# Two warming matmuls instead of three at each of the last five waits of the first search

## The chip, the core and the metric

The kernel runs on one core of a Trainium2 chip. The metric is device time in microseconds (us), the median of several runs; lower is better. The times shown here are those of the core itself, from one launch of the whole program.

## What is computed

Two gated steps follow one another on `x`, four batches of 256 rows by 256 columns, all in float32.

```python
def _L0_xattn_ref(h, adj_raw, Wq, Wk, gamma_raw):      # h = ctx_512, adj_raw = layernorm(x)
    Q = (h @ Wq.T).reshape(b, n, H, d).transpose(0, 2, 1, 3)
    K = (h @ Wk.T).reshape(b, n, H, d).transpose(0, 2, 1, 3)
    sim = jnp.einsum('bhnd,bhmd->bnm', Q, K) / (jnp.sqrt(jnp.float32(d)) * H)
    k = max(1, int(n * TOP_K_RATIO))                    # 76 of 256
    threshold = jax.lax.top_k(sim, k)[0][:, :, -1:]
    A_learned = jax.nn.sigmoid(sim) * (sim >= threshold)
    A_learned = (A_learned + jnp.swapaxes(A_learned, -1, -2)) * 0.5
    return (1.0 - gamma) * adj_raw + gamma * A_learned

x = x + jnp.tanh(g_xattn[0]) * _L0_xattn_ref(ctx_512, _layernorm(x), Wq, Wk, gamma_raw)
x = x + jnp.tanh(g_ffn[0]) * _L0_ffn_ref(_layernorm(x), ...)   # 8 experts, top 2, and a shared expert
```

The second step sends every row through eight experts of width 176 and a shared expert of width 704 (silu of a gate times an up projection, then a down projection), weights the experts by a router, and adds everything to `x`.

## The kernel before, in words

The program is written by hand: each engine has its own list of instructions, in the order of the code, and semaphores tie the lists together. Nothing is scheduled by a tool, so TensorE does its work exactly in the order in which the code issues it.

**The search.** For each batch of 256 rows the 76th largest similarity of each row is wanted. VectorE finds it in ten rounds (`ROUNDS`). A round takes the eight largest values of each row (MAX8) and then overwrites them (MATCH_REPLACE8), each for the two halves of 128 rows; every one of these instructions raises the semaphore `topk_step` by one, so a round raises it by four. In the tenth round, `first_adjacency`, each half has its MAX8 (L747) and then an instruction that compares the scores with the threshold and multiplies by the sigmoid (L732, it writes `adj`), which raises `adj_done`.

**What follows the first search.** TensorE adds, in `first_x2`, the base, `adj` and its transpose in PSUM. `straight(r)` (L361) adds `adj[r]` and `turned(c, r)` (L357) adds a transposed tile. It waits for `adj_done` 1, does `straight(0)`, `turned(0, 0)` and `turned(0, 1)`, waits for `adj_done` 2, does `turned(1, 0)`, with which the first half of the new `x` is whole (`x2_ready` 1), and then the second half. VectorE takes the statistics of each half (L754, L756, L758), GpSimd raises the variance to the power -0.5 (L967), VectorE normalises (L762 and L767, it writes `y`), TensorE transposes `y` (L375, L380), ScalarE and VectorE split it in a high and a low part, and with these the first gate and up projections (L446) of the first batch can start. GpSimd splits the weights in two parts (L979); its fifth and sixth piece wait until `y` is done (L1006).

**The rest.** From there 36 steps (`NSLOT`, nine for each of four batches) run through `gate_up` and `down`. The searches, statistics and transposes of the later batches lie between these steps.

**Warming matmuls.** At several places TensorE is given matmuls whose result nobody reads, bf16, 128 by 128 by 512, made from constants, by `keep_warm`. Their number at each place stands in the constants of L70. The place in question stands between `first_base` (L350), which needs the first search's inputs only, and `first_x2`. `WARM_ROUND` is their number at each of five waits, for `topk_step` 28, 30, 32, 34 and 36: the first is reached when seven rounds are over, the last when nine are.

```python
first_base()
for half_round in range(2 * (ROUNDS - 3), 2 * (ROUNDS - 1) + 1):
    pe.wait_ge(topk_step, 2 * half_round)
    keep_warm(WARM_ROUND)
first_x2()
keep_warm(WARM_STATS)
first_transpose_y()
```

Of the kernel before, what the change touches and what calls it, by code (L numbers as in the profile page):

```python
# [66 lines left out]
QUIET = 4  # L67


WARM_LOAD, WARM_COPY, WARM_CTX, WARM_QK, WARM_SIM, WARM_ROUND, WARM_STATS, WARM_Y = 6, 1, 5, 2, 2, 3, 6, 1  # L70


GU = [n for n, (what, _) in enumerate(PIECES) if what == "gu"]
# [1006 lines left out]
```

## Time and profile before

| | us |
|---|---|
| Median of three runs | 174.56 |
| Lowest, highest | 174.37, 175.37 |
| The profiled execution, its own time | 174.5 |
| Its span, from the first instruction to the last | 172.7 |
| TensorE busy in it (97% of the span) | 167.6 |
| VectorE busy in it (77%) | 133.4 |
| GpSimd busy in it (49%) | 84.6 |
| ScalarE busy in it (43%) | 75.1 |

How to read the rows further down. PE is TensorE's matmul part, PEld its weight loads, which can run beside matmuls, DVE is VectorE, ACT ScalarE, POOL GpSimd. A row of a timeline has the start in us from the span's start, the time from there to the end of the last instruction in the row, engine, line, operation, what it writes and reads, the shapes, and how many instructions are merged in it; in brackets stands the idle time before it and who ended that. A row of the chain of work that ended last has the start and length of a piece of that chain. A row of the windows has the stretch and its length, then the busy us and the count of instructions of PE, PEld, DVE, ACT and POOL, the granted TensorE clock as a share of full, the share of the DMA engines and GB/s. A row for one line has the least, median and greatest duration in ns. Matmuls overlap: the record of one is longer than the distance to the next. A float32 matmul leaves two records, a transpose one.

### The profile page before, as it was taken

The numbers are of one execution on the slowest core, as the hardware profiler recorded it, in microseconds if no ns is written. First come the engines' busy times: TensorE is split into PE (matmuls) and PEld (weight loads), VectorE is DVE, ScalarE is ACT, GpSimd is POOL, SyncE is SP. The second block draws the span as 40 slices with busy tenths as digits, with TensorE's granted clock in tenths as the row PEclk, the third lists the DMA queues.
The fourth block names the chain that finished last, engine by engine and source line by source line (L and its number), as shares of the span: only waits on it lengthen the run. The fifth ranks groups of instructions, "written<-read, shape, count | busy, mean of one in ns | idle before, by whom it ended". The sixth has DMA issues, their size and how long they took to land.

```text
span 172.7 us, 3666 instructions
## 1 busy us (share of the span) xinstructions
PE 167.6 (97%) x1346; PEld 155.2 (90%) x1346; DVE 133.4 (77%) x441; ACT 75.1 (43%) x140; POOL 84.6 (49%) x92
## 2 busy tenths in 40 slices
PE   8799999999999999999999999999999999999993
PEld 3335559999999999999999999999999999999992
DVE  2899889999989797999978897999778712433552
ACT  3589435894554352512352635322524324223330
POOL 2659749999999232712243424432353134233231
PEclk9999999999999999999999999999999999999999
DMA  4996634443000000111000000210000002010001
GB/s 135 310 403 242 223 112 115 132 128 88 0 2 8 0 0 4 19 11 64 1 2 0 4 0 1 33 61 0 4 2 0 4 0 32 12 53 0 0 4 61
DMA packets 4882, 9.79 MB, mean 57 GB/s; under 512 B 480, under 2 KB 3120, under 8 KB 4864
## 3 DMA queue, kind: packets, MB, share of 16 engines
q1 hardware_dynamic: 4816, 9.47, 18.4%
q8 instruction: 11, 0.18, 0.4%
q0 software_dynamic: 48, 0.08, 0.2%
q14 instruction: 7, 0.06, 0.1%
HBM read 7.98 MB, written 1.05 MB: 52 GB/s over the span
## 4 chain that ended last, share of the span: by engine, by line
PE 92%; DMA 3%; DVE 1%; SPq 1%; issue 0%; DVEq 0%; ACT 0%
PE gate L446 28%; PE up L446 25%; PE down L477 8%; PE down L479 8%; PE down L485 8%; DMA qk_sb<-qk_in 3%; PE gate L510 3%; PE misc L411 1%; PE up L510 1%; PE misc L409 1%; PE gate L331 1%; PE misc L394 1%; PE misc L386 1%; PE sim_ps L485 1%; PE sim_ps L477 1%; PE sim_ps L479 1%
## 5 line engine op out<-in xcount | busy, mean ns | idle before, releaser
L985 POOL TENSOR_TENSOR h_lo<-h,h_hi 128x512 fp32r<-128x512 f32 (+1 forms) x36 | 42.1, 1169 | 71.5 <-ACT h_hi L642 68.2
L642 ACT ACTIVATE h_hi<-h 128x512 fp32r<-128x512 f32 (+1 forms) x32 | 19.4, 605 | 39.6 <-DVE h L860 34.2
L446 PE MATMUL gate<-yT_hi,w_hi 128*128 128x256 f32 x136 | 35.7, 286 | 0.1
L446 PE MATMUL gate<-yT_hi,w_lo 128*128 128x256 f32 x136 | 34.6, 278 | 0.0
L446 PE MATMUL up<-yT_hi,w_hi 128*128 128x256 f32 x128 | 32.4, 277 | 0.0
L446 PE MATMUL up<-yT_hi,w_lo 128*128 128x256 f32 x128 | 32.4, 277 | 0.0
L979 POOL TENSOR_TENSOR w_lo<-raw,w_hi 128x1024 fp32r<-128x1024 f32 (+1 forms) x13 | 29.9, 2311 | 2.9 <-ACT w_hi L550 2.1
L477 PE MATMUL down<-w_hi,h_hi 128*128 128x256 f32 x125 | 31.2, 280 | 0.0
L479 PE MATMUL down<-w_lo,h_hi 128*128 128x256 f32 x125 | 30.9, 278 | 0.0
L856 DVE TENSOR_TENSOR h<-gate,c_sb 128x512 f32<-128x512 f32 (+1 forms) x24 | 15.4, 641 | 14.7 <-ACT gate L624 14.6
L446 PE MATMUL gate<-yT_lo,w_hi 128*128 128x256 f32 x136 | 26.8, 277 | 0.0
L720 DVE MAX8 top<-work 128x8 f32<-128x256 f32 x70 | 26.1, 415 | 0.2
L446 PEld LDWEIGHTS gate<-yT_hi,w_hi 128*128 128x128 f32 x136 | 25.6, 189 | 0.5 <-issue 0.3
L724 DVE MATCH_REPLACE8 work<-top,work 128x256 f32<-128x256 f32 x64 | 25.8, 410 | 0.0
L446 PEld LDWEIGHTS gate<-yT_hi,w_lo 128*128 128x128 f32 x136 | 25.6, 188 | 0.0
L446 PE MATMUL up<-yT_lo,w_hi 128*128 128x256 f32 x128 | 25.2, 277 | 0.0
L446 PEld LDWEIGHTS up<-yT_hi,w_lo 128*128 128x128 f32 x128 | 24.1, 188 | 0.0
L446 PEld LDWEIGHTS up<-yT_hi,w_hi 128*128 128x128 f32 x128 | 24.0, 188 | 0.0
L624 ACT ACTIVATE gate<-gate 128x512 f32<-128x512 f32 (+1 forms) x24 | 13.1, 546 | 24.5 <-PE up L446 24.4
L479 PEld LDWEIGHTS down<-w_lo,h_hi 128*128 128x128 f32 x125 | 23.5, 188 | 0.0
L477 PEld LDWEIGHTS down<-w_hi,h_hi 128*128 128x128 f32 x125 | 23.5, 188 | 0.0
L446 PEld LDWEIGHTS gate<-yT_lo,w_hi 128*128 128x128 f32 x136 | 20.7, 188 | 0.0
(158 smaller groups left out, 271.7 us busy)
## 6 DMA issues: line engine op xcount, KB each, us to landing
raw<-wpack SPq DMA_DIRECT2D x12, 512.0 KB, 4.4
xs<-x SPq DMA_DIRECT2D x4, 256.0 KB, 6.8
out<-xs SPq DMA_DIRECT2D x8, 128.0 KB, 1.8
c_sb<-cT SPq DMA_DIRECT2D x4, 128.0 KB
raw<-wpack SPq DMA_DIRECT2D x1, 256.0 KB, 2.6
qk_sb<-qk_in SPq DMA_DIRECT2D x1, 192.0 KB, 5.7
qk_sb<-qk_in SPq DMA_DIRECT2D x1, 96.0 KB, 2.6
const_sb<-const POOLq DMA_DIRECT2D x1, 80.0 KB, 3.4
```

The source lines that it names most:

```text
L446: last = pe.matmul(banks[half][s % 2][:, q * NTOK:(q + 1) * NTOK], w[:, wk], y_part[:, g, k * NTOK:(k + 1) * NTOK], start=(y_part is yT_hi ...
L477: pe.matmul(rows_of_sum(r), h_hi[:, s % 3, rows(q, r)], w_hi[:, at:at + D], start=m in (0, C_SLOT) and q == 0 and new_bank, stop=False, sk ...
L479: return pe.matmul(rows_of_sum(r), h_hi[:, s % 3, rows(q, r)], w_lo[:, at:at + D], start=False, stop=chunks[q] == CHUNKS, skip_group_check ...
L485: return pe.matmul(rows_of_sum(r), h_lo[:, s % 3, rows(q, r)], w_hi[:, at:at + D], start=False, stop=m == SLOTS - 1, skip_group_check=True)
L510: pe.matmul(ps[:, :], ones[:, 0:P], ones, start=True, stop=True)
L624: act.activation(gate_ps[s % 2][:, 0:cols], gate_ps[s % 2][:, 0:cols], ACT.Silu).then_inc(silu_done, 1)
L642: act.activation(h_hi[:, s % 3, 0:cols], h32[:, s % 2, 0:cols], ACT.Copy).then_inc(hhi_done, 1)
L720: dve.max(top8[:, r, :], source(k, r)).then_inc(topk_step, 1)
L724: dve.match_replace(work[:, r, :], top8[:, r, :], source(k, r), -BIG).then_inc(topk_step, 1)
L856: dve.tensor_tensor(h, gate_ps[s % 2][:, 0:cols].rearrange("p (q n) -> p q n", n=NTOK), c_sb[:, g % 2, None, :].to_broadcast([P, cols // N ...
L979: pool.tensor_tensor(w_lo[:, cols], raw[:, n % RING, 0:w], w_hi[:, cols].bitcast(F32), ALU.subtract).then_inc(wlo_done, 1)
L985: pool.tensor_tensor(h_lo[:, s % 3, 0:cols], h32[:, s % 2, 0:cols], h_hi[:, s % 3, 0:cols].bitcast(F32), ALU.subtract).then_inc(hlo_done, 1)
```

## The change

One constant: `WARM_ROUND` goes from 3 to 2. At each of the five waits two warming matmuls are issued in place of three, ten in place of fifteen. The waits stay.

```diff
-WARM_LOAD, WARM_COPY, WARM_CTX, WARM_QK, WARM_SIM, WARM_ROUND, WARM_STATS, WARM_Y = 6, 1, 5, 2, 2, 3, 6, 1
+WARM_LOAD, WARM_COPY, WARM_CTX, WARM_QK, WARM_SIM, WARM_ROUND, WARM_STATS, WARM_Y = 6, 1, 5, 2, 2, 2, 6, 1
```

On TensorE, between the base (L350) and the first use of `adj` (L361), the list of instructions reads as follows before, with the semaphores that each waits for:

```order
L350 MATMUL sim_ps<-base,const_sb 128x256
L510 MATMUL gate<-const-bfloat16-1.0 128x512 [waits topk_step]
L510 MATMUL gate<-const-bfloat16-1.0 128x512 x2
L510 MATMUL gate<-const-bfloat16-1.0 128x512 [waits topk_step]
L510 MATMUL gate<-const-bfloat16-1.0 128x512 x2
...
L361 MATMUL gate<-adj,const_sb 128x256 [waits adj_done,sim_copied]
```

and in the changed kernel:

```order
L350 MATMUL sim_ps<-base,const_sb 128x256
L510 MATMUL gate<-const-bfloat16-1.0 128x512 [waits topk_step]
L510 MATMUL gate<-const-bfloat16-1.0 128x512
L510 MATMUL gate<-const-bfloat16-1.0 128x512 [waits topk_step]
L510 MATMUL gate<-const-bfloat16-1.0 128x512
...
L361 MATMUL gate<-adj,const_sb 128x256 [waits adj_done,sim_copied]
```

One matmul is gone after each of the five waits, nothing else moved on TensorE, and the lists of VectorE, ScalarE, GpSimd and the DMA queue are the same.

## Rows read from the trace of the kernel before

**Rows 1.** The page's span, busy shares, and engines of the chain that ended last.
```profile
span 172.7 us, 3666 instructions
PE 167.6 (97%) x1346; PEld 155.2 (90%) x1346; DVE 133.4 (77%) x441; ACT 75.1 (43%) x140; POOL 84.6 (49%) x92
...
PE 92%; DMA 3%; DVE 1%; SPq 1%; issue 0%; DVEq 0%; ACT 0%
```

**Rows 2.** Pieces of that chain around the first use of `adj`.
```profile
17.49 3.28 PE gate L510 x15
20.77 0.43 PE gate L361 x2
...
21.64 0.24 PE gate L357 x2
21.90 0.45 DVE st L754
```

**Rows 3.** Timeline of PE from the warming matmuls to the transposes of `y`.
```profile
17.32 3.44 PE L510 MATMUL gate<-const-bfloat16-1.0 128*128 128x512 bf16 x15
20.61 0.59 PE L361 MATMUL gate<-adj,const_sb 128*128 128x256 f32 x2
...
21.48 0.39 PE L357 MATMUL gate<-const_sb,adj 128*128 128x128 f32 x2
...
22.36 1.47 PE L510 MATMUL gate<-const-bfloat16-1.0 128*128 128x512 bf16 x6
24.03 0.44 PE L375 MATMUL misc<-const_sb,y 128*128 128x128 f32 x2 [0.20 <-DVE y L762]
```

**Rows 4.** Timeline of DVE: the search's last rounds, then statistics and the first `y`.
```profile
16.26 0.74 DVE L720 MAX8 top<-work 128x8 f32<-128x256 f32 x2
...
17.37 0.41 DVE L724 MATCH_REPLACE8 work<-top,work 128x256 f32<-128x256 f32 x1
17.70 0.75 DVE L720 MAX8 top<-work 128x8 f32<-128x256 f32 x2
...
18.81 0.41 DVE L724 MATCH_REPLACE8 work<-top,work 128x256 f32<-128x256 f32 x1
...
19.60 0.48 DVE L732 SCALAR_TENSOR_TENSOR adj<-misc,top,th 128x256 f32<-128x256 f32 x1
...
20.45 0.48 DVE L732 SCALAR_TENSOR_TENSOR adj<-down,top,th 128x256 f32<-128x256 f32 x1
21.90 0.43 DVE L754 BATCH_NORM_STATS2 st<-gate 128x6 f32<-128x256 f32 x1 [0.97 <-PE gate L357]
...
23.43 0.54 DVE L762 TENSOR_SCALAR y<-gate,mv,rs 128x256 f32<-128x256 f32 x1
```

**Rows 5.** Timeline of PEld: the loads ahead of L361 and L375.
```profile
20.39 0.41 PEld L361 LDWEIGHTS gate<-adj,const_sb 128*128 128x128 f32 x2
...
24.02 0.20 PEld L375 LDWEIGHTS misc<-const_sb,y 128*128 128x128 f32 x2 [0.69 <-DVE y L762]
```

**Rows 6.** Durations of the matmuls of line 375.
```profile
L375 PE MATMUL misc<-const_sb,y x2: 272/300/328, 24.0 to 24.2; 128*128 128x128 f32 x2
```

**Rows 7.** Windows of the first and the last stretch after the first search.
```profile
25.50:62.00 36.50, 36.50 (x318) 36.35 (x318) 34.23 (x115) 21.41 (x38) 32.71 (x26) 1.00 0.21 56
...
134.00:169.50 35.50, 35.50 (x311) 35.46 (x311) 14.11 (x38) 11.34 (x22) 10.99 (x10) 1.00 0.06 13
```

**Rows 8.** Timeline of POOL: the weight pieces that wait for `y`.
```profile
24.97 4.73 POOL L979 TENSOR_TENSOR w_lo<-raw,w_hi 128x1024 fp32r<-128x1024 f32 x2 [0.84 <-DVE y L767]
```

**Rows 9.** Timeline of PE near the start of the program.
```profile
0.76 2.72 PE L510 MATMUL gate<-const-bfloat16-1.0 128*128 128x512 bf16 x6 [0.76 <-PEq L1074]
...
6.15 1.25 PE L510 MATMUL up<-const-bfloat16-1.0 128*128 128x512 bf16 x5
8.26 0.70 PE L331 MATMUL gate<-qk_sb 64*128 64x256 f32 x2 [0.86 <-DMA qk_sb<-qk_in]
```

**Rows 10.** The window in which most of that gap lies.
```profile
7.00:8.00 1.00, 0.40 (x2) 0.00 (x0) 1.00 (x5) 0.97 (x2) 0.81 (x4) 1.00 0.97 286
```

## The prediction

> **What bounds the kernel now.** I read the page first. Its span is 172.7 us, and the chain of work that ended last is TensorE for 92% of it [rows 1]. The reader should take from this that a microsecond at which TensorE starts earlier is worth something only where TensorE is then not stopped by someone else. So the second view is the chain piece by piece, around the place of the change. There the fifteen warming matmuls themselves are a piece of it: they stand in the chain from 17.49 to 20.77, the first use of `adj` follows with no gap, and VectorE's statistics follow that at 21.90 [rows 2]. VectorE had stood idle for 0.97 us before these statistics, waiting for TensorE [rows 4]. That is the sign that work nobody reads is holding up work that somebody waits for.
>
> The third view is the timelines of the two engines side by side. TensorE begins the fifteen at 17.32 and they run without a break to 20.76 [rows 3]. If five waits lay between them, breaks should be seen, so I compare with VectorE. The five waits ask for `topk_step` 28, 30, 32, 34 and 36. A round raises it by four; the round whose MAX8 pair starts at 16.26 is the eighth, so 28 stood before 16.26, 30 comes with the end of that pair at 16.26 + 0.74 = 17.00, 32 with the replacement that ends at 17.37 + 0.41 = 17.78, 34 with the pair that ends at 17.70 + 0.75 = 18.45, and 36 with the replacement that ends at 18.81 + 0.41 = 19.22 [rows 4]. The groups of three start at 17.32, 17.98, 18.63, 19.29 and 19.94 (three times the spacing below). Each starts after its semaphore: 28 and 30 are passed before, 32 is 0.85 us early, 34 0.84 and 36 0.72. None of the five waits is a wait; TensorE came late to all of them and then lags behind the search. `adj` for the first half is there at 19.60 + 0.48 = 20.08 [rows 4], and L361 starts at 20.61 [rows 3].
>
> **What the change removes.** One warming matmul costs its distance to the next, not its record. The six of L510 and the fifteen give it: the records of a row span 3.44 us for fifteen, one record is 0.38, so (3.44 - 0.38) / 14 = 0.219 us [rows 3]. Five of them are 5 x 0.219 = 1.09 us of TensorE's time. How much of it is on the path is set by what is late next.
>
> Step by step, with two in each group, from the same start of 17.32: first group at 17.32, second at 17.76, third at 18.20 (32 stood at 17.78, no wait), fourth at 18.63 (34 stood at 18.45, no wait). The fifth would start at 19.07, but 36 stands only at 19.22, and an engine goes on about 0.05 us after its releaser: VectorE's `y` ends at 23.43 + 0.54 = 23.97 and TensorE's load starts at 24.02 [rows 4, 5]. So the fifth group starts at 19.27 and has issued its two by 19.27 + 2 x 0.219 = 19.71. Now TensorE is ahead of VectorE. It stops for `adj` until 20.08 + 0.05 = 20.13. What is late next is therefore the search itself, and of 1.09 us only 20.61 - 20.13 = 0.48 can be saved.
>
> **What the stop adds.** While warming matmuls are in flight the weights of L361 are loaded beside them, at 20.39, ahead of its matmul at 20.61 [rows 5, 3]. After the change nothing is in flight, and the load begins only at 20.13. No row of before shows L361 so, but the transposes of `y` start from a stop. Their load starts at 24.02 and their first matmul at 24.03 [rows 5, 3], so the load doesn't stand in front in full; the first matmul has 328 ns where the second has 272 [rows 6], so the restart costs 0.01 + 0.06 = 0.07 us. The bounds: 0 if L361's load can be hidden, since its stationary side is the constant identity, and 0.19 if a whole load stands ahead (half of the two-load row at 20.39, 0.41 us, is about 0.20) [rows 5]. I take 0.07, the row that is the nearest: same engine, same kind of releaser, same clock. This leaves 0.48 - 0.07 = **0.41 us**, between 0.29 and 0.48.
>
> The Trainium skill speaks on this in "TensorE: Matmul & The Clock Gate", section "Architectural detail: the array is 16× 32×32, not 1× 128×128": a matmul can begin before its weight load is over. By that rule the trace agrees: the transposes' first matmul starts 0.01 us after its load. The sum by the rule is the 0.41 above; with a load that has to be over first it would be 0.29.
>
> **Does the saving stay?** The second half of `adj` is ready at 20.45 + 0.48 = 20.93, so it can be used from 20.98 [rows 4]. `turned(1, 0)`, its first user, started 21.48 - 20.61 = 0.87 us after L361 [rows 3]. Moved up by 0.41 it would start at 21.07; its load goes about 0.1 us earlier, 20.97. That is level with 20.98, so this second wait takes 0.01 us at most of the 0.41. More than 0.42 could not be saved here in any case, which closes the upper bound of 0.48 too. The statistics then start at about 21.49, and VectorE's idle time before them falls from 0.97 to about 0.56. From there VectorE, GpSimd's power, VectorE's `y` and the transposes follow one another without anything fixed in time: TensorE's six matmuls that end at 22.36 + 1.47 = 23.83 move up with it, and the gap of 0.20 before L375 stays [rows 3]. GpSimd's next pieces of weights, which would be the danger, are released by `y` itself at 24.97, and so move up too [rows 8]. After that TensorE is busy for 36.50 of 36.50 us and for 35.50 of 35.50 in the last batch [rows 7], so an earlier start is an earlier end.
>
> Sum for the profiled execution: 174.5 - 0.41 = 174.1 us, span 172.7 - 0.4 = 172.3. The median of the runs stands 0.06 above the profiled execution, so 174.56 - 0.41 = 174.15.
>
> **Rivals.** *The gain is absorbed.* Something between `y` and the 36 steps is not released by the search and becomes the bound: a transfer, or a weight piece that comes at its own time. For it: GpSimd is busy for 32.71 of 36.50 us in the first batch [rows 7]. Against it: its chain hangs on `y` [rows 8]. It would give 174.56, no change.
>
> *The clock falls (slower).* Its place is the stretch from 19.7 to the transposes of `y`. At the very start of the program six warming matmuls take (2.72 - 0.63) / 5 = 0.42 us each, with 0.63 for one record, and at 6.15 five take (1.25 - 0.38) / 4 = 0.22 [rows 9]; these distances are the levels of 1.2 and 2.4 GHz for 512 columns. The page's granted clock reads 1.00 in both, so here I go by distances. The change makes a gap of 20.13 - 19.71 = 0.42 us and one of 0.20 at 19.07. If TensorE fell to the lower level at that place, the four steps from L361 to the end of `turned(1, 0)`, 21.88 - 20.77 = 1.11 us in the chain [rows 2], would take 1.1 more, and then the six warming matmuls, with what stands ahead of them, would reach past the first `y`: (22.36 - 20.61) = 1.75 us at half speed from 20.2 ends at 23.7, six at 0.22 to 0.42 end at 25.0 to 26.2, where the transposes stood at 24.03. That is 1.0 to 2.2 us slower, 175.6 to 176.8, about 176.1. It decides as soon as gaps of this size are enough. Against it: TensorE had a gap of 0.86 us before 8.26, in a window in which it was busy for 0.40 of 1.00 us, and the granted clock there is 1.00 [rows 9, 10]; the fifteen that follow later run at 0.219. The Trainium skill's page "TensorE: Matmul & The Clock Gate", section "HAM oscillation — how this bites in real kernels", speaks against the change: long idle gaps between bursts bring the half rate back. By that rule the time would be this rival's; the trace so far shows only that 0.86 us was not long enough.
>
> *The whole removed time is saved*, 174.56 - 1.09 = 173.47. This needs `adj` at 19.5, where the timeline has it at 20.08 [rows 4]. It could only be if the semaphore stood much earlier than the record's end. *The change does nothing*: the warming matmuls would have to be off the path. They are on it [rows 2], and TensorE's list of instructions holds ten in place of fifteen.
>
> **How the numbers follow.** The forecast (0.3 to 0.5 us gained) has 0.78, absorbed or next to nothing 0.12, the clock 0.05, the full saving 0.05. The range must also take in how the runs scatter: before, from 174.37 to 175.37 around 174.56. The forecast alone, with such a scatter, is 173.8 to 174.7; the absorbed case reaches to 174.9. I give 173.7 to 174.9. A change of 0.5%, about what a measurement of this kernel can tell from no change, is 0.87 us. The forecast of 0.41 (0.24%) and the absorbed case lie inside it. Faster by more: the full saving and a lucky median, 0.08. Slower by more: the clock, with some scatter, 0.07. The same: 0.85.
>
> **What would show it.** On TensorE: ten L510 in place of fifteen between L350 and L361, a short break before the ninth, then an idle time before L361 that VectorE's L732 ends, L361 at about 20.14 to 20.2, L357's third at 21.07, statistics at 21.49, the first transposes at 23.6, and the first L446 0.4 us before its old 25.41, with everything later moved by the same. Wrong would be: a distance of 0.4 us between warming matmuls after 20 (the clock), an L361 that starts well after 20.3 (the restart), or an L446 that starts 0.4 us earlier while the end of the span does not (absorbed).

## The result, and the profile after

| | us |
|---|---|
| Before, median of 22 runs (lowest) | 174.76 (174.37) |
| After, median of 22 runs (lowest) | 174.31 (173.79) |
| Ratio, 95% interval | 0.9962, 0.9947 to 0.9976 |
| Profiled execution after, its own time; its span | 174.1; 172.3 |

The ratio is a gain of 0.66 us, with an interval from 0.42 to 0.93. Faster, but by less than the 0.87 us that were called the bound of what can be told. The forecast was 0.41 us, just under the interval's lower end. Some executions of most kernels here, the one before too, take 3 to 9 us more, with TensorE at its lower level from about 11 to 24 us in the two of them that were profiled; the ratios leave them out, and the medians in the table, which differ by 0.45 us, do not.

The page of the changed kernel, for [rows 1]: the chain that ended last had TensorE and, for 3%, a DMA in it; now it has VectorE for 10%, and the search's two lines are named.

```profile
span 172.3 us, 3656 instructions
...
PE 87%; DVE 10%; issue 1%; DVEq 0%; ACT 0%
```

The chain piece by piece, for [rows 2]. Where 3.28 us of warming matmuls stood, the search's last rounds stand, and then `adj`:

```profile
18.20 0.46 DVE work L724 x2
...
18.90 0.43 DVE top L747
...
19.35 0.50 DVE adj L732
19.85 0.14 issue
19.98 0.67 PE gate L361 x2
...
21.10 0.24 PE gate L357 x2
...
21.36 0.44 DVE st L754
```

TensorE's timeline after, for [rows 3]:

```profile
17.27 2.39 PE L510 MATMUL gate<-const-bfloat16-1.0 128*128 128x512 bf16 x10
19.98 0.67 PE L361 MATMUL gate<-adj,const_sb 128*128 128x256 f32 x2 [0.33 <-DVE adj L732]
20.49 0.38 PE L357 MATMUL gate<-const_sb,adj 128*128 128x128 f32 x2
...
23.49 0.44 PE L375 MATMUL misc<-const_sb,y 128*128 128x128 f32 x2 [0.20 <-DVE y L762]
...
24.87 0.36 PE L446 MATMUL gate<-yT_hi,w_hi 128*128 128x256 f32 x1
```

VectorE's timeline after, for [rows 4]:

```profile
19.35 0.48 DVE L732 SCALAR_TENSOR_TENSOR adj<-misc,top,th 128x256 f32<-128x256 f32 x1
...
20.21 0.48 DVE L732 SCALAR_TENSOR_TENSOR adj<-down,top,th 128x256 f32<-128x256 f32 x1
21.36 0.43 DVE L754 BATCH_NORM_STATS2 st<-gate 128x6 f32<-128x256 f32 x1 [0.67 <-PE gate L357]
```

TensorE's weight loads after, for [rows 5]:

```profile
19.04 0.12 PEld L510 LDWEIGHTS gate<-const-bfloat16-1.0 128*128 128x128 bf16 x2 [0.36 <-DVE work L724]
19.95 0.30 PEld L361 LDWEIGHTS gate<-adj,const_sb 128*128 128x128 f32 x2 [0.80 <-issue]
...
20.83 0.30 PEld L357 LDWEIGHTS gate<-const_sb,adj 128*128 128x128 f32 x2
```

The last of these rows is the load of `turned(1, 0)`. In the kernel before it reads:

```profile
21.37 0.30 PEld L357 LDWEIGHTS gate<-const_sb,adj 128*128 128x128 f32 x2
```

Read together: the fifth group now waits for the search (load at 19.04, released by L724), and L361 waits for L732. That is what was forecast. The sizes are not quite right. Against the search, the first L357 stood 21.04 - 20.08 = 0.96 us behind the end of L732 before, and stands 20.49 - 19.83 = 0.66 behind it now: 0.30 saved, where the working has 0.41. The same is left further down: the first L446 stood 25.41 - 20.08 = 5.33 us behind it and stands 24.87 - 19.83 = 5.04 behind it, 0.29 less. Against TensorE's own start of the warming matmuls it stood at 21.04 - 17.32 = 3.72 and stands at 20.49 - 17.27 = 3.22: 0.50 saved. The two differ because the search was 0.25 us earlier in this execution (19.83 for 20.08) and TensorE only 0.05. The first L446 is 25.41 - 24.87 = 0.54 us earlier, the span 0.4 shorter. The long stretch behind moved with it. Its windows, for [rows 7]:

```profile
25.10:61.60 36.50, 36.50 (x318) 36.35 (x317) 34.07 (x114) 21.24 (x37) 32.56 (x26) 1.00 0.20 56
...
133.60:169.10 35.50, 35.50 (x311) 35.46 (x311) 14.10 (x38) 11.35 (x22) 10.99 (x10) 1.00 0.06 13
```

TensorE is full again in both, so what was gained ahead of L446 was not given back.

### The profile page after: what moved, and what is told of

Same layout as the page of the kernel before. It is cut to its first block, busy times and chain, and to the rows that moved or that the text cites. A ratio compares the mean times of both kernels' runs of the same rounds, so it can differ in the third digit from the quotient of the medians.

```text
span 172.3 us, 3656 instructions
## 1 busy us (share of the span) xinstructions
PE 166.7 (97%) x1341; PEld 154.7 (90%) x1341; DVE 133.3 (77%) x441; ACT 75.3 (44%) x140; POOL 84.7 (49%) x92
## 3 DMA queue, kind: packets, MB, share of 16 engines
HBM read 7.98 MB, written 1.05 MB: 52 GB/s over the span
## 4 chain that ended last, share of the span: by engine, by line
PE 87%; DVE 10%; issue 1%; DVEq 0%; ACT 0%
PE gate L446 28%; PE up L446 26%; PE down L477 8%; PE down L479 8%; PE down L485 8%; DVE work L724 4%; DVE top L720 3%; PE gate L510 2%; PE misc L411 1%; PE misc L409 1%; PE misc L394 1%; PE misc L386 1%; PE sim_ps L485 1%; PE sim_ps L479 1%; PE sim_ps L477 1%; PE up L331 1%
## 5 line engine op out<-in xcount | busy, mean ns | idle before, releaser
L446 PE MATMUL gate<-yT_hi,w_hi 128*128 128x256 f32 x136 | 35.7, 286 | 0.1
L446 PE MATMUL gate<-yT_hi,w_lo 128*128 128x256 f32 x136 | 34.6, 278 | 0.0
L446 PE MATMUL up<-yT_hi,w_hi 128*128 128x256 f32 x128 | 32.5, 277 | 0.0
L446 PE MATMUL up<-yT_hi,w_lo 128*128 128x256 f32 x128 | 32.5, 277 | 0.0
L446 PE MATMUL gate<-yT_lo,w_hi 128*128 128x256 f32 x136 | 26.8, 278 | 0.0
L720 DVE MAX8 top<-work 128x8 f32<-128x256 f32 x70 | 26.1, 415 | 0.2
L446 PEld LDWEIGHTS gate<-yT_hi,w_hi 128*128 128x128 f32 x136 | 25.6, 189 | 0.5 <-issue 0.3
L724 DVE MATCH_REPLACE8 work<-top,work 128x256 f32<-128x256 f32 x64 | 25.7, 409 | 0.0
L446 PEld LDWEIGHTS gate<-yT_hi,w_lo 128*128 128x128 f32 x136 | 25.6, 188 | 0.0
L446 PE MATMUL up<-yT_lo,w_hi 128*128 128x256 f32 x128 | 25.2, 278 | 0.0
L446 PEld LDWEIGHTS up<-yT_hi,w_lo 128*128 128x128 f32 x128 | 24.1, 188 | 0.0
L446 PEld LDWEIGHTS up<-yT_hi,w_hi 128*128 128x128 f32 x128 | 24.0, 188 | 0.0
L446 PEld LDWEIGHTS gate<-yT_lo,w_hi 128*128 128x128 f32 x136 | 20.7, 188 | 0.0
```

The source lines that it names most:

```text
L446: last = pe.matmul(banks[half][s % 2][:, q * NTOK:(q + 1) * NTOK], w[:, wk], y_part[:, g, k * NTOK:(k + 1) * NTOK], start=(y_part is yT_hi ...
L720: dve.max(top8[:, r, :], source(k, r)).then_inc(topk_step, 1)
L724: dve.match_replace(work[:, r, :], top8[:, r, :], source(k, r), -BIG).then_inc(topk_step, 1)
```

## The experiments

The theory: in the kernel before, TensorE is behind the search, so its warming matmuls are on the path; taken away, the search is the bound. The main rivals: each matmul is worth its own time; the place in the search matters; the gain is general; the clock falls; the stop has a price that can be avoided. What the text calls "behind the search" is the distance to the end of the first L732, when the first half of `adj` is there. All ratios are to the kernel before, on the same chip.

**e1: four at each wait.**

```diff
-WARM_LOAD, WARM_COPY, WARM_CTX, WARM_QK, WARM_SIM, WARM_ROUND, WARM_STATS, WARM_Y = 6, 1, 5, 2, 2, 3, 6, 1
+WARM_LOAD, WARM_COPY, WARM_CTX, WARM_QK, WARM_SIM, WARM_ROUND, WARM_STATS, WARM_Y = 6, 1, 5, 2, 2, 4, 6, 1
```

> Four warming matmuls at each of the five waits, twenty in all (the kernel before has fifteen, the change ten). Path theory (the warming matmuls of the kernel before run back to back and end after `adj` is ready, so every further one is on the path at its distance of 0.219 us): 1.09 us slower than before, ratio 1.006; L361 stands 0.219 x 20 = 4.4 us after the first of them, with no idle time ahead of it. Rival (what changed with the change is not the place in the path but something general, such as load or scatter of the runs): within 0.3 us of before.

Measured: 1.0055, 1.0031 to 1.0080, or 0.96 us slower (0.54 to 1.40).

```profile
17.78 4.54 PE L510 MATMUL gate<-const-bfloat16-1.0 128*128 128x512 bf16 x20
22.15 0.59 PE L361 MATMUL gate<-adj,const_sb 128*128 128x256 f32 x2
...
20.08 0.48 DVE L732 SCALAR_TENSOR_TENSOR adj<-misc,top,th 128x256 f32<-128x256 f32 x1
```

L361 stands 22.15 - 17.78 = 4.37 us behind the first of the twenty, with no idle time, and 1.59 us behind the end of L732. In this direction every warming matmul is on the path, at 0.219 us.

**e2: one at each wait.**

```diff
-WARM_LOAD, WARM_COPY, WARM_CTX, WARM_QK, WARM_SIM, WARM_ROUND, WARM_STATS, WARM_Y = 6, 1, 5, 2, 2, 3, 6, 1
+WARM_LOAD, WARM_COPY, WARM_CTX, WARM_QK, WARM_SIM, WARM_ROUND, WARM_STATS, WARM_Y = 6, 1, 5, 2, 2, 1, 6, 1
```

> One warming matmul at each of the five waits. Path theory (with ten the search is already what is late, so a further five buy nothing): the same time as the change, 0.4 to 0.7 us under before, with about 0.3 to 0.4 us of idle time ahead of L361 or a little more. Rival (each removed matmul is worth its 0.219 us): 1.09 us under the change, 1.5 or more under before. Clock rival: more gaps bring the lower level, warming matmuls 0.42 us apart after 20 us, 1 to 2 us slower.

Measured: 0.9972, 0.9950 to 0.9993, or 0.49 us under before. Ten fewer are worth no more than five fewer, so the rival of 0.219 us for each, 1.5 us or more in all, is outside the interval (0.12 to 0.87).

```profile
18.75 0.39 PE L510 MATMUL gate<-const-bfloat16-1.0 128*128 128x512 bf16 x1 [0.39 <-DVE work L724]
19.70 0.67 PE L361 MATMUL gate<-adj,const_sb 128*128 128x256 f32 x2 [0.55 <-DVE adj L732]
20.20 0.39 PE L357 MATMUL gate<-const_sb,adj 128*128 128x128 f32 x2
...
19.06 0.48 DVE L732 SCALAR_TENSOR_TENSOR adj<-misc,top,th 128x256 f32<-128x256 f32 x1
```

L357 is 20.20 - 19.54 = 0.66 us behind the search, to the hundredth as in the change; only the idle time grew.

**e3 and e9: none at the waits.**

```diff
-WARM_LOAD, WARM_COPY, WARM_CTX, WARM_QK, WARM_SIM, WARM_ROUND, WARM_STATS, WARM_Y = 6, 1, 5, 2, 2, 3, 6, 1
+WARM_LOAD, WARM_COPY, WARM_CTX, WARM_QK, WARM_SIM, WARM_ROUND, WARM_STATS, WARM_Y = 6, 1, 5, 2, 2, 0, 6, 1
```

> No warming matmul at the five waits, so TensorE stands idle from about 17.3 to 20.1 us. Path theory alone: as the change, 0.4 to 0.7 us under before. Clock rival: after a gap of 2.8 us TensorE falls to the lower level, the matmuls from L361 to the first L446 are up to twice as far apart, and the time is 1 to 2 us over the change, so slower than before.

Measured in e3: 1.0006, 0.9964 to 1.0047. No gain shows; the interval, from 0.63 us faster to 0.82 slower, is too wide to say more. The executions fell in two groups by the mean granted clock of their span, which asked for a profile of one of them.

> No warming matmul at the five waits, looked at again for a profile: of the eight undisturbed executions before, four had a mean granted clock of 0.998 to 1.000 and 173.9 to 174.3 us, four had 0.980 to 0.990 and 175.1 to 176.5. Clock theory: the gap of 2.8 us ahead of L361 lets TensorE fall to the lower level in about half of the executions; where it does, a stretch between 20 and 26 us has a granted clock of about 0.5 and the first L446 stands 1 to 2.5 us later. Rival: the lower clock lies elsewhere, ahead of the search or in the 36 steps.

Measured in e9: 0.9997, 0.9965 to 1.0029. In nine executions the clock was 0.999 or 1.000 in four, which took 174.16 to 174.45 us, and 0.980 to 0.990 in five, which took 174.70 to 176.65. The profile is one of the latter. Its timeline of TensorE, the row of VectorE that releases it, and two of its windows (the granted clock is the third number from the end):

```profile
19.84 0.67 PE L361 MATMUL gate<-adj,const_sb 128*128 128x256 f32 x2 [2.23 <-DVE adj L732]
...
21.01 0.99 PE L361 MATMUL sim_ps<-adj,const_sb 128*128 128x256 f32 x2
...
25.81 0.36 PE L446 MATMUL gate<-yT_hi,w_hi 128*128 128x256 f32 x1 [0.35 <-ACT yT_hi L603]
```
```profile
19.21 0.48 DVE L732 SCALAR_TENSOR_TENSOR adj<-misc,top,th 128x256 f32<-128x256 f32 x1
```
```profile
18.00:20.00 2.00, 0.16 (x1) 0.19 (x2) 1.97 (x8) 1.53 (x2) 2.00 (x2) 1.00 0.67 186
...
22.00:24.00 2.00, 1.78 (x7) 0.82 (x7) 1.29 (x6) 0.21 (x1) 1.13 (x2) 0.50 0.64 223
```

TensorE stands idle for 2.23 us, resumes at full level, and is granted 0.50 from 22 to 24, the level of 1.2 GHz. From the end of L732 to the first L446 it takes 25.81 - 19.69 = 6.12 us, in the change 24.87 - 19.83 = 5.04: a price of 1.08 us there. At the start of the last pair of L898, 150.11 us behind the end of L732 here and 149.35 in the change, 0.76 us of it is left. The clock rival of the prediction is real and at the place it was given. Its size was put too high for this execution: against the kernel before, the first L446 is 6.12 - 5.33 = 0.79 us later, where the rival had 1.0 to 2.2. The nine executions of e3 and e9 with a clock of 0.980 to 0.990 took 174.70 to 176.65 us, with a median of 175.47. And it did not come with ten warming matmuls or with five (e2), but with none, in about half of the executions.

**e4: three fewer, elsewhere.** The waits keep their three.

```diff
-WARM_LOAD, WARM_COPY, WARM_CTX, WARM_QK, WARM_SIM, WARM_ROUND, WARM_STATS, WARM_Y = 6, 1, 5, 2, 2, 3, 6, 1
+WARM_LOAD, WARM_COPY, WARM_CTX, WARM_QK, WARM_SIM, WARM_ROUND, WARM_STATS, WARM_Y = 6, 1, 5, 2, 1, 3, 6, 1
```

> Three warming matmuls at each of the five waits as before, but one instead of two after each similarity (three fewer, all ahead of L350). Path theory: TensorE is late as a whole, so three fewer anywhere ahead of `adj` make it reach L361 0.66 us earlier, where `adj` has it wait; the gain is that of the change, 0.4 to 0.7 us. Rival (it matters that they are taken at the waits of the search): no gain.

Measured: 0.9972, 0.9950 to 0.9995, or 0.49 us under before, as in e2. The same gain without a touch on the five waits. In the timeline of weight loads the groups of three now wait for the search, and L361 too, whose load stands 0.12 us behind the end of L732 at 20.39:

```profile
18.81 0.33 PEld L510 LDWEIGHTS gate<-const-bfloat16-1.0 128*128 128x128 bf16 x3 [0.33 <-DVE top L720]
19.59 0.33 PEld L510 LDWEIGHTS gate<-const-bfloat16-1.0 128*128 128x128 bf16 x3 [0.45 <-DVE work L724]
20.51 0.30 PEld L361 LDWEIGHTS gate<-adj,const_sb 128*128 128x128 f32 x2 [0.59 <-issue]
```

It is not where in the search the matmuls stand, but how much TensorE has to do ahead of `adj`.

**e5, e6 and e10: a longer search.** One VectorE instruction that nobody reads, ahead of the first round.

```diff
+        spare = sb("spare", [P, 512])
...
             x_stats(0)
+            dve.memset(spare[:, :], 0.0)
             topk_rounds(0, 0, ROUNDS - 1)
```

In the kernel before:

> The kernel before with one more VectorE instruction ahead of the first search, a memset of a spare tile, 128 by 512, 0.4 to 0.6 us, that nobody reads. Path theory: `adj` is ready that much later, which TensorE's lag of 0.48 us hides; 0 to 0.2 us slower than before. Rival (the search is on the path already before the change): 0.4 to 0.6 us slower.

Measured: 1.0002, 0.9981 to 1.0022, from 0.33 us faster to 0.38 slower. The rival's 0.4 to 0.6 us is excluded, if barely. In the profile TensorE is still late, with no idle time ahead of the old L361, which is 20.58 - 20.10 = 0.48 us behind the search (line numbers are one higher from L204 on, two from L908):

```profile
20.58 0.59 PE L362 MATMUL gate<-adj,const_sb 128*128 128x256 f32 x2
...
19.62 0.48 DVE L733 SCALAR_TENSOR_TENSOR adj<-misc,top,th 128x256 f32<-128x256 f32 x1
```

So the search of the kernel before has room. How much the memset took of it is not as certain as its 0.48 us look, for the reason that e10 shows below.

In the changed kernel:

> The changed kernel with the same memset ahead of the first search. Path theory: with ten warming matmuls the search is what is late, so the whole 0.4 to 0.6 us is added, and the gain of the change is gone: the time is that of before. Rival (the search is not on the path of the changed kernel either): as the change, 0.4 to 0.7 us under before.

Measured in e6: 0.9982, 0.9965 to 0.9999, between what the two theories expect. The same kernel once more, for its profile:

> The changed kernel with the memset of 0.48 us ahead of the first search, again, for an undisturbed profile. Path theory: the first MAX8 starts 0.48 us later against the copy of kT than without it, and everything up to L446 keeps its distance to the search: `adj` to L357 0.66 us, as in the change. Its time is 0.3 to 0.5 us over the change, 0 to 0.4 us under before. Rival: L361 doesn't wait for `adj` although it comes later.

Measured in e10: 0.9976, 0.9960 to 0.9992. By time, these two don't settle it: the time of before, expected first, lies just outside both intervals; 0 to 0.4 us under it, expected then, does not, but the rise over the change (e8: 0.9975) doesn't show. The profile of e10 says why the memset is a weaker probe than planned. VectorE and TensorE:

```profile
5.99 0.48 DVE L908 MEMSET spare<- 128x512 f32 x1
6.49 0.43 DVE L721 MAX8 top<-misc 128x8 f32<-128x256 f32 x1
...
19.94 0.48 DVE L733 SCALAR_TENSOR_TENSOR adj<-misc,top,th 128x256 f32<-128x256 f32 x1
```
```profile
20.57 0.67 PE L362 MATMUL gate<-adj,const_sb 128*128 128x256 f32 x2 [0.34 <-DVE adj L733]
21.07 0.39 PE L358 MATMUL gate<-const_sb,adj 128*128 128x128 f32 x2
```

L358, the old L357, is again 21.07 - 20.42 = 0.65 us behind the search: in this execution the search is the bound, as the theory has it. But in some executions VectorE waits for the first similarity anyway, and the memset then fills a wait. In e11 this wait is 0.47 us:

```profile
6.33 0.43 DVE L720 MAX8 top<-misc 128x8 f32<-128x256 f32 x1 [0.47 <-PE misc L341]
```

From the start of kT's copy to the first MAX8 there are 1.33 to 1.51 us in six profiles without the memset, 1.78 to 1.80 in three (e1, e4, e11), and 1.85 to 1.96 in the three with it. So in executions like those three, a third of nine, the memset costs about 0.1 us and not 0.48. On the mean of the nine that would still be (6 x 0.48 + 3 x 0.1) / 9 = 0.35 us, an estimate, and neither ratio shows it. Why so little of the longer search shows in the time stays open.

**e7: the stop bridged.** One at each of four waits, four at the fifth.

```diff
-                keep_warm(WARM_ROUND)
+                keep_warm(4 if half_round == 2 * (ROUNDS - 1) else 1)
```

> One warming matmul at each of the first four waits and four at the fifth (eight in all), so that TensorE is still warm and has a matmul in flight when `adj` comes. Restart theory (a load and a matmul from a stop cost about 0.07 us more than behind a running matmul, and the wait itself another 0.07): no idle time ahead of L361, L357 follows 0.43 us after it in place of 0.51, and the first L446 stands about 0.1 us earlier against the search than in the change, so 0.5 to 0.8 us under before. Rival (the restart costs nothing): L446 stands where it does in the change.

Measured: 0.9954, 0.9921 to 0.9987, whose interval holds the ratio of the change. The profile decides:

```profile
19.33 1.04 PE L510 MATMUL gate<-const-bfloat16-1.0 128*128 128x512 bf16 x4 [0.39 <-DVE work L724]
20.27 0.67 PE L361 MATMUL gate<-adj,const_sb 128*128 128x256 f32 x2
20.78 0.38 PE L357 MATMUL gate<-const_sb,adj 128*128 128x128 f32 x2
...
20.24 0.30 PEld L361 LDWEIGHTS gate<-adj,const_sb 128*128 128x128 f32 x2 [0.37 <-issue]
19.64 0.48 DVE L732 SCALAR_TENSOR_TENSOR adj<-misc,top,th 128x256 f32<-128x256 f32 x1
```

There is no idle time ahead of L361, and still the load starts 20.24 - 20.12 = 0.12 us behind `adj`, the records are 0.67 long and L357 stands 20.78 - 20.12 = 0.66 behind the search. My expectation was wrong. The price isn't that of a stopped engine: it is paid in every profile in which L361's load itself has to wait for `adj`, with matmuls running ahead or not.

**e8 and e11: both kernels once more.**

> The changed kernel again, beside the others on the same chip. Path theory: 0.4 to 0.7 us under before; L361 waits for `adj`, and the gain differs from profile to profile by how late TensorE was in the kernel before.

Measured in e8: 0.9975, 0.9956 to 0.9995, or 0.44 us. L361 waits 0.32 us for L732 in its profile, and L357 is 20.60 - 19.95 = 0.65 behind the search.

> The kernel before once more, for a second profile of it. Phase theory (TensorE's arrival hangs on the transfer of the context, the search on the first transfer and the first similarity, and they move against each other from execution to execution): L361 again with no idle time ahead of it, but its distance to the end of L732 is another than 0.53 us, between 0.2 and 1.1. Rival: the distance is 0.5 us again, so the kernel's gain has to be found elsewhere.

The profile of e11, 174.99 us:

```profile
20.97 0.59 PE L361 MATMUL gate<-adj,const_sb 128*128 128x256 f32 x2
21.40 0.38 PE L357 MATMUL gate<-const_sb,adj 128*128 128x128 f32 x2
...
19.87 0.48 DVE L732 SCALAR_TENSOR_TENSOR adj<-misc,top,th 128x256 f32<-128x256 f32 x1
```

L361 is 20.97 - 20.35 = 0.62 us behind the search here (0.53 before), L357 1.05 (0.96). So this execution would have gained 1.05 - 0.66 = 0.39 us, the first one 0.30. The phase theory expected another distance than 0.53, and 0.62 is another, but not by much; the spread over the other profiles, further down, says more.

## Why the prediction was right, and where its sizes were off

**What bounds.** Right. That the warming matmuls were on the path was read from the gapless row of fifteen and from five semaphores that had long been reached. e1 shows it from one side (0.96 us for five more), e5 from the other (a longer search costs nothing that shows), e4 from a third (three fewer elsewhere do the same).

**How much of 1.09 us can be saved.** What was named as the limit was right: what is late next is `adj`. e2 shows that the next five matmuls are worth nothing that can be told.

**The restart term.** Mis-sized. I took 0.05 us from `adj` to the load and 0.07 for the first matmul, from the transposes of `y`, which have one record each. Measured: 0.12 to the load (19.83 to 19.95, the same in e2, e4, e7 and e8), 0.03 to the matmul, and 0.67 against 0.59 for the pair of records. The working puts L357 at 20.63, 0.55 behind the end of L732; it stands 0.66 behind it in the profiles where L361 waits, 0.65 in e8, e9 and e10. That is 0.11 too little, and the saving against the search is 0.30 in place of 0.41. It was also explained wrongly, as a matter of a stopped engine, which e7 refutes. What the profiles show is that the load is taken 0.22 us ahead of its matmul where `adj` is there already (20.39 and 20.61), and 0.03 ahead where it is not; why the pair then takes 0.67 was not tried. The Trainium skill's rule, in "TensorE: Matmul & The Clock Gate", section "Architectural detail: the array is 16× 32×32, not 1× 128×128", that a matmul can begin before its weight load is over, holds in this trace too (load 19.95, matmul 19.98), but the 0.11 us lie elsewhere: 0.07 in the load's later start, 0.04 in what follows.

**The second wait.** Passed over too lightly. `turned(1, 0)` needs the second half of `adj`, and the working let this wait close off only what goes beyond 0.42 us. By its own numbers the limit was 21.37 - 20.98 = 0.39. With 0.12 us from `adj` (20.93) to the load in place of 0.05 it is 21.37 - 21.05 = 0.32, an estimate. After the change the load stands at 20.83, 0.14 behind the end of the second L732 at 20.69. So against the search hardly more than the measured 0.30 could be saved, even had the first wait cost nothing. It is also why e7 could have shown only some 0.02 us of its expected 0.1 at L446; what it decides rests on the first L357.

**The step that was missing.** I took the lag of TensorE, 0.48 us, as a property of the kernel. It is one draw. The search starts by the first transfer and the first similarity, TensorE's later work by the transfer of the context [rows 9], and the distance between them changes from execution to execution. From the matmul that the context releases (8.26 before) to the start of L350 it is 8.20 us in each of the nine profiles listed below except e4, which has 0.65 less, while from the first MAX8 to that matmul it is 1.93 us in e7 and 2.67 in e2. From the start of L350 to the first L357 the kernel before has 21.04 - 16.46 = 4.58 us, with the change 0.66 from the end of L732. So each profile tells what the change would have gained there, (start of L350) + 4.58 - (end of L732) - 0.66: 0.30 before, 0.50 after, 0.28 in e1, 0.83 in e2, 0.02 in e7, 0.54 in e8, 0.81 in e9, 0.40 in e11, and 0.12 in e4 (with 0.66 added for its three matmuls). The runs with the memset are left out. The mean of these nine is 0.42 us. This is an estimate; it lies at the low end of the first interval (0.42 to 0.93) and in the middle of that of e8. The gain of the change is thus a mean over a phase. That this mean meets the forecast of 0.41 is partly luck: one size was 0.11 too high, and the profile shown was one with less lag than the mean. The measured 0.66 is about 0.25 above both, and its interval reaches down to 0.42; whether the estimate misses something, these runs don't tell.

**Later stages.** Right: TensorE full in both windows, GpSimd's pieces moved with `y` (24.97 before, 24.43 after). L446 was 0.54 us earlier and the span 0.4 shorter. The rest, about 0.1 us, is within what this stretch varies by: from the first L446 to the start of VectorE's last pair of L898 it takes 144.18 us before, 144.31 after, 144.17 in e7 and 144.37 in e8.

**The rivals.** Absorbed: no, the interval excludes 1. The whole 1.09 us: outside the interval, and e2 shows why. The clock: not with ten warming matmuls nor with five (e2), yes with none. The evidence I gave against it, that a gap of 0.86 us at 8.26 left the clock at 1.00, was weak: it was one execution. In the profile of e3 the gap at the same place was 1.34 us, and the granted clock is 0.50 from 11 us on; in that of e2 it was 1.24 us, and the clock stays at 1.00. The section of the Trainium skill that the prediction names for this rival ("TensorE: Matmul & The Clock Gate", "HAM oscillation — how this bites in real kernels") tells of a kernel whose waits for transfers are longer than its bursts of matmuls. That is far from the gap of 0.42 us that the change was to make, so it lent this rival less than the prediction says; the trace of e9, with 2.23 us, is the nearer case.

**The chances.** 0.66 us is under the bound of 0.87, so the case "the same", with 0.85, is what came. The forecast proper, 0.3 to 0.5 us with 0.78, was less sure than that: the measured 0.66 lies above it, the lower part of its interval and the 0.44 of e8 lie in it.

## What to carry to other kernels

Filler is work that nobody reads, given to an engine to keep it busy while it waits. It is free only as long as the engine arrives at the wait before its releaser. Compare the start times of the groups with the times at which the semaphores are reached: if no wait ever waits, and what stands behind is waited for, the filler is work on the path. Take away as much as lets the engine arrive just before its releaser. Here fewer than that was worth nothing more (e2), and none at all cost the clock in about half of the executions (e3, e9). Where two chains that start from different transfers meet, one profile gives one draw of the lag between them, and the gain of moving one of them is a mean over several.

## What was not expected of the hardware

- A TensorE load that waits for a VectorE result started 0.12 us after the end of the record of L732 in every profile where it waits, but 0.05 after that of L762 [rows 4, 5], and 0.05 or 0.06 after those of L720, L724 and L767. What makes the difference (the operation, or how many semaphores are waited for) was not tried.
- In e9 TensorE resumed at full level after 2.23 us idle and fell only then: 1.00 up to 21 us, 0.54 from 21 to 22, 0.50 from 22 to 24. The cost lands on work behind the resumption: the first L361 has the 0.67 us of the other profiles, the second 0.99 where it has 0.60 after the change. This is one profile.
- How early TensorE's matmuls get short at the start of the program differs between executions, and the search can wait for them: two records of L341 took 0.67 us together before and 1.16 in e11, and VectorE waited 0.47 us for them. The granted clock reads 1.00 there in both, so that this is the clock is read from the lengths alone. The first of these rows is that of before, the second that of e11:

```profile
5.21 0.67 PE L341 MATMUL misc<-kT,qT 128*128 128x256 f32 x2 [0.22 <-DVE kT L905]
...
5.13 1.16 PE L341 MATMUL misc<-kT,qT 128*128 128x256 f32 x2 [0.18 <-DVE kT L905]
```
